# Sums of squares of the cross keys: keys as the moving operand on four column groups, then a copy and transposes

## The diff under test

For each chunk, an even step `l_ss` now has the table `halves`, widened with zeros to 128x32, as the loaded weights, and four stretches of 512 squares as the moving operand, each for its own group of 32 columns of the array; one 2-column product as before does the 17th tile, into a second bank. VectorE copies the 128x512 sums from PSUM to `sumT_x`. The odd step `l_ss` transposes that copy in four tiles, and VectorE scales the result into `k_ss` by two instructions instead of one. The order of the opening is changed to match.

```diff
-    for k in range(4):
-        opening += [("c_v", k), ("l_ss", k)]
-    opening += [("l_sq", 1), ("s_parts", 0), ("s_parts", 1), ("l_v", 0)]
-    for k in range(3):
-        opening += [("c_v", 4 + k), ("l_ss", 4 + k)]
-    opening += [("l_v", 1), ("l_ss", 7), ("l_qT", 0), ("s_v", 0)]
+    opening += [("c_v", 0), ("l_ss", 0), ("c_v", 1), ("l_ss", 1), ("l_sq", 1), ("c_v", 2), ("c_v", 3), ("s_parts", 0),
+                ("s_parts", 1), ("l_v", 0), ("c_v", 4), ("l_ss", 2), ("c_v", 5), ("l_ss", 3), ("c_v", 6), ("l_v", 1),
+                ("l_qT", 0), ("s_v", 0)]
...
-        halves = sb("halves", [P, 2])
+        halves = sb("halves", [P, HEAD_ROWS])
...
                     elif name == "l_ss":
-                        ch, piece = divmod(i, PIECES)
-                        if piece == 0:
-                            squares_to = bank()
+                        ch = i // 2
+                        if i % 2 == 0:
+                            squares_to, turned_to = bank(), bank()
                             pe.wait_ge(sq_ready.sem, sq_ready.of(sec.x, ch + 1))
-                        n = -(-KT // PIECES)
-                        for j in range(piece * n, min((piece + 1) * n, KT)):
-                            last = mm(squares_to[:, 2 * j:2 * j + 2], xk2[:, j * P:(j + 1) * P], halves[:],
-                                      start=True, stop=True)
-                        if piece == PIECES - 1:
+                            for up in range(KT // 4):
+                                lo = up * HEAD_ROWS
+                                mm(squares_to[lo:lo + HEAD_ROWS, :], halves[:], xk2[:, up * S:(up + 1) * S], start=True,
+                                   stop=True, tile_position=(0, lo), skip_group_check=True)
+                            mm(turned_to[:, P - 2:P], xk2[:, (KT - 1) * P:], halves[:, 0:2], start=True, stop=True
+                               ).then_inc(g_ready.sem, 1)
+                        else:
+                            pe.wait_ge(g_taken.sem, g_taken.at(sec, took[name, i] - 1))
+                            used = 3 * HEAD_ROWS + 2
+                            for t in range(4):
+                                last = turn(turned_to[:, t * P:t * P + used], sumT_x[0:used, t * P:(t + 1) * P],
+                                            ident[0:used, 0:used])
                             last.then_inc(g_ready.sem, 1)
...
-                    elif name == "l_ss" and i % PIECES == PIECES - 1:
-                        ch = i // PIECES
-                        V.tensor_scalar(k_ss[:].rearrange("p (j h) -> p j h", h=XH)[:, :, 2 * ch:2 * ch + 2],
-                                        took()[:, 0:2 * KT].rearrange("p (j h) -> p j h", h=2), 1.0 / XD,
-                                        RMS_EPS ** 2, ALU.mult, ALU.max).then_inc(g_taken.sem, 1)
+                    elif name == "l_ss" and i % 2 == 0:
+                        V.tensor_copy(sumT_x[:], took()).then_inc(g_taken.sem, 1)
+                    elif name == "l_ss":
+                        ch = i // 2
+                        src, to = took(), k_ss[:].rearrange("p (j h) -> p j h", h=XH)[:, :, 2 * ch:2 * ch + 2]
+                        V.tensor_scalar(to[:, 0:KT - 1, :].rearrange("p (up t) h -> p up t h", t=4),
+                                        src.rearrange("p (t up h) -> p up t h", t=4, h=HEAD_ROWS)[:, :, :, 0:2], 1.0 / XD,
+                                        RMS_EPS ** 2, ALU.mult, ALU.max)
+                        V.tensor_scalar(to[:, KT - 1, :], src[:, P - 2:P], 1.0 / XD, RMS_EPS ** 2, ALU.mult, ALU.max
+                                        ).then_inc(g_taken.sem, 1)
```

More of the change, by code:

```diff
@@ L115 @@
             "s_max": 1, "s_maxT": 1, "x_T": C, "s_head": 1, "x_head": 2, "x_out": T // 2, "r_T": C, "r_logits": 1,
-            "s_sums": 1, ("l_ss", 0): 1, ("l_ss", 4): 1, "r_places": 1, "s_outT": C, "s_out": T // 2}
+            "s_sums": 1, ("l_ss", 0): 2, ("l_ss", 2): 2, "r_places": 1, "s_outT": C, "s_out": T // 2}
 SCORES = {"x_scores": 2, "s_scores": 1, "c_k": -(-SCP // 512), "c_v": 1, "l_k": 1, "l_v": 1}
@@ L122 @@
           "l_stats", "l_norm", "l_sq", "l_qss", "l_qn", "r_stats", "r_norm", "r_best")
-PRODUCT_SIGNALS = {**PRODUCTS, "s_sums": HEADS_UP}
+PRODUCT_SIGNALS = {**PRODUCTS, "s_sums": HEADS_UP, **{("l_ss", i): 1 for i in range(2 * C)}}
 SCORE_SIGNALS = {**SCORES, "x_scores": 2 * COL_TILES}
@@ L515, in _ @@
                                                 ).then_inc(q_powered.sem, 1)
-                    elif name == "l_ss" and i % PIECES == PIECES - 1:
-                        ch = i // PIECES
+                    elif name == "l_ss" and i % 2:
+                        ch = i // 2
                         pool.wait_ge(g_taken.sem, g_taken.at(sec, TOOK[sec.kind][name, i]))
@@ L566, in _ @@
                         if i:
-                            act.wait_ge(g_ready.sem, g_ready.at(sec, PRODUCED[sec.kind]["l_ss", PIECES * i - 1]))
+                            act.wait_ge(g_ready.sem, g_ready.at(sec, PRODUCED[sec.kind]["l_ss", 2 * i - 2]))
                         nc.scalar.activation(xk2, xk[:, i, :], ACT.Square).then_inc(sq_ready.sem, 1)
@@ L591, in _ @@
                             act.wait_ge(kb_ready.sem, kb_ready.of(sec.x, 1))
-                            act.wait_ge(g_ready.sem, g_ready.at(sec, PRODUCED[sec.kind]["l_ss", C * PIECES - 1]))
+                            act.wait_ge(g_ready.sem, g_ready.at(sec, PRODUCED[sec.kind]["l_ss", 2 * C - 2]))
                         if j == 0:
```

## The program it belongs to

```python
def rmsnorm(x, gamma):
    norm = jnp.sqrt(jnp.sum(x * x, axis=-1, keepdims=True)) * x.shape[-1] ** (-0.5)
    return x / jnp.maximum(norm, RMS_EPS) * gamma
...
kv = jnp.concatenate([xn @ Wkv.T, ln @ Wlkv.T], axis=1)   # context rows, then the 512 tokens
k, v = (kv[..., :INNER], kv[..., INNER:])
q, k, v = (split_heads(q), split_heads(k), split_heads(v))
qn = rmsnorm(q, qn_g) * SCALE
kn = rmsnorm(k, kn_g)
attn = jnp.einsum('bhid,bhjd->bhij', qn, kn)
```

## The kernel as it stood

| | before |
| --- | --- |
| median of runs | 2210.53 us |
| profiled execution | 2204.75 us |
| its span | 2203.0 us |
| TensorE products busy | 1901.6 us (86%) |
| VectorE busy | 1131.6 us (51%) |
| ScalarE busy | 777.3 us (35%) |
| GpSimd busy | 396.1 us (18%) |

### Profiler output for the unedited kernel

The page is one execution under the profiler, slowest core; times in us unless marked ns, Lnnn a source line. Parts: engine busy times, 40 slices in busy tenths (PEclk is TensorE's granted clock), DMA queues, the critical chain, the costliest instruction groups (busy, mean ns, idle before and its releaser), DMA issues. The chain is left out here.

```text
span 2203.0 us, 33607 instructions
## 1 busy us (share of the span) xinstructions
PE 1901.6 (86%) x11823; PEld 1081.5 (49%) x11823; DVE 1131.6 (51%) x2376; ACT 777.3 (35%) x1210; POOL 396.1 (18%) x404
## 2 busy tenths in 40 slices
PE   3679888989898989998999899988989957999995
PEld 2236335633563446344634463455347334867764
DVE  7614864595458555854684468456742641201111
ACT  1033453345233523452345234523442712032130
POOL 1003102400240024002400240033003010312303
PEclk8589999999999999999999899999999968999998
DMA  7503300520160016001600160016000003423314
GB/s 239 51 2 81 38 2 31 96 23 2 54 92 4 2 62 86 1 11 53 87 2 11 58 82 2 11 56 72 2 12 7 1 14 112 123 89 66 91 48 105
DMA packets 97316, 109.09 MB, mean 50 GB/s; under 512 B 9088, under 2 KB 91873, under 8 KB 97032
## 3 DMA queue, kind: packets, MB, share of 16 engines
q1 hardware_dynamic: 83136, 84.97, 19.2%
q0 software_dynamic: 9984, 12.77, 3.2%
q10 hardware_dynamic: 4048, 9.29, 1.2%
HBM read 70.85 MB, written 42.53 MB: 51 GB/s over the span
## 5 line engine op out<-in xcount | busy, mean ns | idle before, releaser
L602 ACT ACTIVATE pr_x<-psum,key_bias,k_inv 128x512 f32<-128x512 f32 x416 | 299.9, 773 | 346.8 <-PE psum L852 319.7
L1118 DVE TENSOR_TENSOR xn_x<-xn_x,pr_x 128x1024 f32<-128x1024 f32 x240 | 292.6, 1219 | 61.0 <-ACT pr_x L602 59.5
L852 PE MATMUL psum<-qT,xk 64*64 64x512 f32 x2176 | 301.7, 625 | 3.5 <-DVE sumT_x L1123 1.6
L864 PE MATMUL psum<-pr_x,xv 64*64 64x512 f32 x2176 | 285.5, 595 | 0.0
L1000 DVE TENSOR_REDUCE nmax<-psum 128x1 f32<-128x512 f32 (+3 forms) x512 | 220.3, 484 | 63.4 <-PE psum L728 58.4
L586 ACT ACTIVATE pr_s<-psum 128x512 f32<-128x512 f32 x320 | 170.4, 609 | 185.1 <-PE psum L728 183.6
L478 POOL TENSOR_TENSOR inv_r<-var_r,minus_half 128x4 f32<-128x4 f32 x8 | 8.1, 1006 | 897.4 <-DVE var_r L976 897.4
L1320 PE MATMUL psum<-xeT,w 128*128 128x384 f32 x512 | 166.6, 488 | 0.0
L1332 PE MATMUL psum<-w,hT 128*128 128x256 f32 x768 | 166.4, 379 | 0.0
L715 PE MATMUL psum<-k_stack,q_stack 96*128 96x512 bf16 (+3 forms) x512 | 125.0, 324 | 38.8 <-DVE nmax L1000 22.1
L1280 ACT ACTIVATE hT<-psum,b 128x384 f32<-128x384 f32 x128 | 74.3, 581 | 237.8 <-PE psum L1320 237.8
(11 more groups left out here) (219 smaller groups left out, 2590.2 us busy)
## 6 DMA issues: line engine op xcount, KB each, us to landing
w<-in_L_ffn_w SPq DMA_DIRECT2D x16, 1024.0 KB, 9.8
parts<-pr_s SPq DMA_DIRECT2D x48, 256.0 KB, 2.1
q_stack<-parts SPq DMA_DIRECT2D x48, 256.0 KB, 9.0
k_stack<-parts SPq DMA_DIRECT2D x48, 256.0 KB, 20.8
cb<-in_ctx SPq DMA_DIRECT2D x8, 1152.0 KB
xe<-expert_in SPq DMA_DIRECT2D x8, 792.0 KB, 6.4
expert_in<-xn_x ACTq DMA_DIRECT2D x12, 512.0 KB, 7.6
xs<-in_x SPq DMA_DIRECT2D x8, 512.0 KB, 4.5
```

The costliest lines, as they stand in the source:

```text
L602: nc.scalar.activation(pr_x[:, (2 * i + hh) % NPX, :], SX(k - 2 + hh), ACT.Exp, bias=bias, scale=k_inv[:, j * XH + h:j * XH + h + 1]).then ...
L852: mm(dst[to:to + XD, :], xk[lo:lo + XD, hp, j * P + to:j * P + to + XD], qT[lo:lo + XD, hp, :], start=True, stop=True, tile_position=(lo, to),
L864: mm(SUMS[rt][to:to + XD, :], xv[lo:lo + XD, j, 2 * hp + hh, :], pr_x[lo:lo + XD, (2 * i + hh) % NPX, :], start=j == 0, stop=j == KT - 1, ...
L1118: V.tensor_tensor(added, both_heads(i - 1) if j == 1 else added, both_heads(i), ALU.add).then_inc(tiles_added.sem, 1)
```

## Measured

The edit cost 0.67% of the run time.

The kernel after takes 2227.11 us, the median of four runs (2222.86 to 2230.22), against 2211.45 us before (now four runs, 2208.97 to 2215.85). The ratio is 1.0067, with a 95% interval of 1.0043 to 1.0091: slower by 0.7%. The profiled execution of after has a span of 2221.1 us, 18.1 us more than that of before.

What follows compares the result with a forecast made beforehand. TensorE was taken to bound the opening: 3.2 us saved a section against a 4.5 us stall, by its timeline a loss of 1.5 us, 12 in eight sections, a little taken off: 2221 us, 2211 to 2228 eight times in ten.

Steps and rivals of the forecast that it cites:

- TensorE sets the pace and the end follows it one for one: In the opening, 409 to 432 us: TensorE is busy almost without a gap; its gain or loss moves the end, in eight sections.
- A stall of 4.5 us: First chunk: TensorE is ready at 412.9, but VectorE's copy, behind the multiplication by q_inv, holds the transposes until 417.4.
- no such wait for the second chunk's copy: Second chunk: its copy was to find VectorE idle and hide behind a c_v product.
- A little less loss was expected of the last section: Last section: no self attention in its opening, so a little was taken off the 12 us loss of eight sections.
- Two chunks give back 3.2 us a section: Sums and transposes on TensorE: a chunk's 3.5 us become 1.9, saving 3.2 us a section if nothing waits.
- four transposes to be half of eight 128x128 ones: Transposes of a chunk's copied sums on TensorE: four were taken as half of 1.08 us, 0.55 us in the sum.
- run at 1.81 us each: TensorE after the stall, from 417.4: c_v products were counted at 1.81 us each, their length in the profile before.
- a loss of 12 us by the sum: Whole kernel: l_qT starts at 431.7 instead of 430.16, so a section loses 1.5 us and eight lose 12.
- The rival named: VectorE reaches the first copy some 3 us earlier, stall below 3.2 us saved, near 2199 us; faster by over 0.3%: 0.14.

## Looking back

### Why the prediction was right in its outcome, and where its steps were wrong

Forecast were 2221 us (2211 to 2228) and a loss; measured were 2227.11 us and a loss of 0.7%. The main cause is a wait that the change creates: between the sums of the first chunk and their transposes TensorE stands idle for 4.34 us in each of seven turns and 3.48 us in the last section, 33.9 us by the trace, until VectorE has copied the sums. This copy stands in VectorE's order behind the multiplication by q_inv, which waits for GpSimd's power of 3.83 us (the norm of the queries). Moving the copy ahead of that multiplication, with TensorE's order untouched, cut the wait to 1.49 us and turned the loss into a gain (0.9932 of the time before, 0.9902 to 0.9962). The wait as such takes about what the new form saves; the granted clock, which falls with it, makes the rest of the loss.

The stretches, added up over eight sections, split the loss (each is the time from the first record of the sums to VectorE's first instruction for qT):

| kernel | us in eight sections | what the step from the row above shows |
| --- | --- | --- |
| before | 169.07 | |
| the change with more products between sums and transposes, no wait | 136.49 | the new form saves 32.6 |
| the change with the wait, filled with unused products, clock at 1.00 | 172.32 | the wait costs 35.8 |
| the change | 187.87 | the lowered clock costs 15.6 |

Point by point:

- *That TensorE sets the pace and the end follows it one for one* held: 18.8 us lost in the stretch, 18.1 in the span of the traces.
- *A stall of 4.5 us, because the copy comes behind the multiplication by q_inv* held: 4.34 us of idle time in the turns, the copy right behind that multiplication, and no such wait for the second chunk's copy. A little less loss was expected of the last section, which has no self attention in its opening; its wait was 3.48 us.
- *Two chunks give back 3.2 us a section* was mis-sized. It is 4.07 us: with no wait, the stretch takes 17.06 us instead of 21.13. The sums and the transposes of a chunk take 1.24 + 0.34 = 1.58 us, not 1.9. I had taken four transposes to be half of eight 128x128 ones, 0.55 us by the length of their group; these, of 98 rows, took 0.34 to the next start (0.50 by the length of their group). Some 0.3 us a section more come from the products around them, which now run back to back: three took 5.26 us, 1.75 each, where the sum had 1.81. The Trainium skill, in "TensorEngine Tiling (Array Packing)", section "Theoretical Speedup", gives up to 4 times for a small dimension of at most 32. The trace agrees: eight 128x32 records of 512 columns took 0.99 us to the next start, and eight 128x128 records of 512 columns in the same opening 3.44 us, 3.5 times as long.
- *Behind the wait the c_v products (those that make the values of the cross attention) run at 1.81 us each* was wrong, and this is the step that failed. In one turn two took 5.49 us together, since the granted clock had fallen in the wait from the 2.4 GHz to the 1.2 GHz level and was 0.61 on average from the wait's end until they were done. Over all eight sections the clock was 0.57 to 0.73 on average in some 6 us behind the wait. With the wait filled by products whose results nobody reads, the clock stayed at 1.00, the two took 3.48 us, and the stretches shrank by 15.6 us; the kernel came to 1.0023 of the time before (0.9999 to 1.0048), against 1.0067 without these products. So without the fall of the clock the change would have been hardly slower, if at all. The Trainium skill has such a case in "TensorE: Matmul & The Clock Gate", section "HAM oscillation — how this bites in real kernels": a wait inside the loop, there for DMA, brings the clock down, and the next work starts at the low clock, each time anew. The trace agrees, with a lowered clock behind all eight waits (seven of 4.34 us and one of 3.48); with the copy moved ahead, there is none behind the waits of 1.49 us.

So the forecast came near by luck in part. It was a loss of 12 us by the sum and 10.5 after a little was taken off; the medians differ by 15.7 and the stretches by 18.8. Two errors went opposite ways: 6.9 us too little saved (32.6 less 8 x 3.2 = 25.6), and 15.6 us of lowered clock that were not in the sum. The rival named was that VectorE reaches the copy some 3 us earlier, so that the change gains; this came about only when the copy was moved ahead in the order, which brought it 2.8 us nearer to the sums' start (from 6.81 to 3.97), and then the change did gain.

### What to carry to other kernels

Where a result goes out to another engine and comes back, look at what stands ahead of it in that engine's order, and not only at how long the copy takes: here a copy of 0.68 us kept TensorE idle for 4.3 us, since VectorE was waiting for GpSimd. Put work of the waiting engine between the two halves, or the copy ahead of the other wait: with three products more in between, the same change is a gain of 1.9% (0.9814 of the time before). And when an idle gap is added to TensorE, reckon with the work behind it at a lowered clock too: here, with gaps of 3.5 to 4.3 us, that came to 15.6 us, almost half of the 35.8 of the wait itself.

### What the runs showed of the hardware that I had not expected

- A gap of 4.34 us in TensorE's work cost more than its length. In one turn the granted clock was 1.00 before it and 0.61 on average over the 6.2 us after it, in which TensorE was wholly busy; a gap of 1.49 us left it at 1.00. The price differed by turn with the same gap. Where the clock fell at the gap's end or within 1 us after it (four turns), the stretch took 23.3 us; where it fell already in the gap (three turns), 23.9 to 24.2. With the gap filled it took 21.6.
- Unused products in a wait made the kernel faster: with 4.05 us of them in a turn the ratio of the change to the kernel before was 1.0023 (0.9999 to 1.0048), against 1.0067 (1.0043 to 1.0091) without them.
- Four matmuls of 512 columns, each on its own group of 32 columns of the array and with all 128 rows, took 0.99 us together to the next start (eight records), where four on the whole array took 3.44 us in the same opening. So they must have run side by side for the most part; the length of a single record (some 0.6 us in both) does not show it.
